# Slice 0 of wx loaded in one piece after the last rows' stores, instead of in three pieces around them

**Profile.** How to read it: one execution, slowest core, us unless ns; L and a number is a source line. 1 busy time by engine, 2 the same in 40 slices (tenths; PEclk the granted TensorE clock), 3 DMA queues, 4 the chain that set the end, 5 groups by cost and what they waited for, 6 DMA issues and landing times.

```text
span 1738.1 us, 37159 instructions
## 1 busy us (share of the span) xinstructions
PE 1619.0 (93%) x13831; PEld 1424.8 (82%) x13831; DVE 1226.7 (71%) x4026; ACT 1284.6 (74%) x2248; POOL 1289.5 (74%) x593
## 2 busy tenths in 40 slices
PE   3999999999999999999999999999999999897680
PEld 1888888888888888888888888888888888697680
DVE  6777777777777777777777777777777776696690
ACT  4777777777777777777777777777777777596680
POOL 6788888888888888988888888888888888400000
PEclk9999999999999999999999999999999999898895
DMA  5566667666666666666666666666666665589999
GB/s 179 171 228 212 206 214 229 204 203 218 228 215 207 212 228 203 209 214 228 217 208 209 227 215 200 211 228 222 206 207 226 217 194 167 183 292 261 263 215 199
DMA packets 322470, 372.62 MB, mean 214 GB/s; under 512 B 79728, under 2 KB 284272, under 8 KB 301168
## 3 DMA queue, kind: packets, MB, share of 16 engines
q1 hardware_dynamic: 316896, 335.23, 58.4%
q0 software_dynamic: 4240, 33.56, 9.3%
q10 hardware_dynamic: 1152, 1.45, 0.2%
HBM read 222.70 MB, written 135.30 MB: 206 GB/s over the span
## 4 chain that ended last, share of the span: by engine, by line
PE 84%; ACT 7%; DMA 3%; DVE 2%; POOL 0%; issue 0%; DVEq 0%; ACTq 0%; SPq 0%
PE gate_ps L451 57%; PE s_ps L429 19%; ACT slices L758 5%; PE q_ps L471 5%; PE p_ps L464 3%; DMA out<-slices 2%; DMA slices<-wx_scratch 1%; ACT extra L753 1%; PE gate_ps L539 0%; DVE slices L939 0%; DMA slices<-xt 0%; ACT gate_ps L690 0%; ACT slices L671 0%; DVE slices L893 0%; DVE slices L892 0%
## 5 line engine op out<-in xcount | busy, mean ns | idle before, releaser
L451 PE MATMUL gate_ps<-slices 128*128 128x256 f16 x9120 | 1112.8, 273 | 4.8 <-ACT gate_ps L679 4.8
L451 PEld LDWEIGHTS gate_ps<-slices 128*128 128x128 f16 x9120 | 892.9, 98 | 136.3 <-ACT gate_ps L679 5.8
L429 PE MATMUL s_ps<-slices 128*128 128x256 f16 x3048 | 418.6, 274 | 10.0 <-POOL slices L822 10.0
L690 ACT ACTIVATE gate_ps<-gate_ps,extra 128x512 f32<-128x512 f32 x384 | 287.1, 748 | 134.0 <-PE gate_ps L451 134.0
L790 POOL TENSOR_TENSOR slices<-slices 128x1024 f32<-128x1024 f32 x127 | 299.4, 2358 | 116.8 <-DMA slices<-stats_scratch 116.7
L429 PEld LDWEIGHTS s_ps<-slices 128*128 128x128 f16 x3048 | 298.9, 98 | 45.7 <-issue 10.0
L792 POOL TENSOR_TENSOR slices<-slices 128x1024 f32<-128x1024 f32 x127 | 299.8, 2361 | 10.0
L679 ACT COPY gate_ps<-s_ps 128x512 f32<-128x512 f32 x512 | 287.4, 561 | 0.1
L785 POOL TENSOR_TENSOR slices<-slices 128x16 f32<-128x16 f32 x66 | 191.4, 2900 | 99.5 <-DVE slices L951 99.5
L967 DVE TENSOR_TENSOR gate_ps<-gate_ps,extra 128x512 f32<-128x512 f32 x128 | 89.5, 699 | 153.8 <-ACT gate_ps L690 153.8
L962 DVE TENSOR_TENSOR extra<-gate_ps,extra 128x512 f32<-128x512 f32 x128 | 88.5, 691 | 123.7 <-ACT gate_ps L690 123.6
(11 more groups left out here) (127 smaller groups left out, 1956.6 us busy)
## 6 DMA issues: line engine op xcount, KB each, us to landing
slices<-stats_scratch SPq DMA_DIRECT2D x127, 1024.0 KB, 5.4
slices<-xt SPq DMA_DIRECT2D x64, 512.0 KB, 8.0
slices<-x SPq DMA_DIRECT2D x64, 512.0 KB, 3.8
x_scratch<-slices SPq DMA_DIRECT2D x64, 512.0 KB, 5.5
out<-slices SPq DMA_DIRECT2D x64, 448.0 KB, 4.7
out<-slices POOLq DMA_DIRECT2D x7, 4096.0 KB, 42.3
wx_scratch<-slices SPq DMA_DIRECT2D x64, 256.0 KB, 3.3
slices<-wx_scratch SPq DMA_DIRECT2D x4, 4096.0 KB, 16.3
```

The source lines that it names most:

```text
L429: last = nc.tensor.matmul(s_ps[k % 2][:, 0:HALF].rearrange("c (j b) -> c j b", b=GB), w, v, start=(n == 0), stop=(n == len(parts) - 1))
L451: last = nc.tensor.matmul(pairs(gate_ps[k][:, :], q), w, v, start=False, stop=(n == len(steps) - 1), skip_group_check=True)
L690: nc.scalar.activation(gate_ps[k][:, :], gate_ps[k][:, :], ACT.Sigmoid, bias=bias[:, b:b + 1], scale=unscale[:, b:b + 1]).then_inc(done, 1)
```

**Old kernel.**

| what | value |
|---|---|
| median time | 1739.66 us |
| profiled execution, its own time | 1739.78 us |
| its span | 1738.1 us |
| granted TensorE clock, mean | 0.973 of full |
| steps of slice 0 began, ended; of slice 1 ended | 1546.5, 1560.4; 1574.7 us |
| first add into out issued | 1554.1 us |
| last add into out issued | 1687.8 us |
| last rows' stores of 64 and 192 KB, median time to landing | 2.4 and 2.5 us |
| early loads of 1856 and 2048 KB, time to landing | 8.5 and 9.2 us |
| loads of 4096 KB x4, median to landing | 16.3 us |
| adds into out of 4096 KB x7, median to landing | 42.3 us |
| VectorE idle in the tail waiting for slice loads | 26.5 us, in two waits |

**Task.**

```python
x = x + conv_lstm(_ln_c(x), W_is, b_is, W_ss, b_ss)      # scan over the 64 rows
t = _to_tokens(x)
t = t + ffn(_ln_t(t), W, V, gamma, beta)

def ffn(x, W, V, gamma, beta):
    Wx = jnp.einsum('bti,hi->bth', x, W)
    flat = Wx.reshape(B * T, H)
    Wx = ((flat - mean(flat)) * rsqrt(var(flat) + 1e-5) * gamma + beta).reshape(B, T, H)
    def step(yt, wx_t):
        yt = sigmoid(wx_t + yt @ V.T)
        return yt, yt
    return swap(scan(step, zeros((B, H)), swap(Wx)))
```

**Modification.** Before, two early loads bring rows 0 to 31 and 32 to 60 of slice 0 while the last three rows are worked off, and the load in the loop brings the last three rows. After, the load in the loop brings all 64 rows, and the early loads and the waits that belong to them are gone.

```diff
             for half in range(2):
                 store_wx(row_two_before, half)
             store_x1(last_row)
-            sp.wait_ge(wx_out[0], 32 * (H - 3))
-            load_slice(0, 0, H // 2, early_in)
             for half in range(2):
                 store_wx(row_before, half, late_stage[0], late=True)
-            load_slice(0, H // 2, H - 3, early_in)
             for half in range(2):
                 store_wx(last_row, half, late_stage[1], late=True)
...
             sp.wait_ge(bn_done, 2 * H)
-            sp.wait_ge(early_in, 32)
             for ws in range(FIRST_KEPT):
...
-                load_slice(ws, 0 if ws else H - 3, H, slice_in)
+                load_slice(ws, 0, H, slice_in)
```

**Predicted.** The prediction took full transfer engines to bound the tail from the first add on: 1739.7 us plus 5.5 us, for 2.3 MB of slice 2's load falling behind that add, gave 1745.2 us, range 1741.0 to 1750.0.

**Effect.** New time over old: 1.0017, so close to no change.

| | before | after |
|---|---|---|
| median time, 20 runs each | 1739.43 us | 1742.55 us |
| range of the runs | 1738.27 to 1740.11 | 1741.93 to 1743.48 |
| ratio, 95% interval | | 1.0017 [1.0011, 1.0023] |
| profiled execution, its own time / span | 1739.78 / 1738.1 us | 1741.95 / 1740.2 us |
| loads of 4096 KB in the tail, median to landing | x4, 16.3 us | x5, 14.4 us |

The change costs 3.1 us. The spans of the two profiled executions differ by 2.1 us only: the one after (1741.95 us) is among the fastest of its 20, the one before (1739.78 us) lies above its median.

What follows compares the result with a forecast made beforehand.

Steps and rivals of the forecast that it cites:

- one term: Tail load chain: slice 2's load issued 5.4 us later, at 1551.6 instead of 1546.2 us, putting about 2.3 MB behind the first add.
- The transfers fill the tail: From the first add at 1554.1 us on, transfer engines are full; the end follows eight slices of adds plus loading still open.
- The gate: Before slice 0's load: last row's stores land in 2.5 us instead of 7.4, so it is issued near 1525.4, not 1530.6 us.
- the shift of the load chain: Loads of slices 0 to 2: slice 2's load is issued 5.4 us later, at 1551.6 instead of 1546.2 us.
- slice 1's 13.1 us: Head of the load chain: slice 0 whole takes as long as slice 1's load, about 13.1 us, landing at 1538.5 us.
- every microsecond of shift is paid in full: Slice 2's load to the end: 2.3 MB at 420 GB/s cost 5.5 us without a gap, passed on by slot reuse.
- The way named for the other side: Load chain: tighter packing, slice 0 in 11 us, shifts slice 2's load only 2 to 3 us; about 1742 us.
- a case that had been given 0.22: Whole kernel: time stays within 0.2% of before, chance 0.22; slower had 0.74, faster 0.04.

**Why the prediction was right in its direction and mechanism, and too large in one term.**

**What carried the change.** The main cause of the 3.1 us: slices are loaded one after the other, each when the last has landed, and slice 2's load went out 3.0 us later (1549.2 instead of 1546.2 us), because slice 0 whole took 12.3 us where its last three rows had taken 2.5, while the chain of loads began only 6.9 us earlier. That put more of its bytes behind the first add into out at 1554.0 us (from 1500 to 1555 us 1.1 MB less was moved than before), where the transfer engines have no room left until the end. It was shown from both sides. With the three loads of slices 0 to 2 issued at once in the changed kernel, each with a semaphore of its own and nothing else altered, the time fell from 1742.55 to 1739.05 us, the level of the kernel before. With 2048 KB more loaded in the tail, for which no computation waits, the kernel before rose by 5.1 us (1739.45 to 1744.59), while its last add was issued only 0.6 us later.

**The transfers fill the tail, and compute does not set its end.** Predicted, and right: from the first add to the end the span is adds and loads. As an estimate from the rates, eight slices of adds at 215 GB/s take 156 us, the loads of slices 3 and 4 at 420 GB/s 20 us, and the rest of slice 2's load some 3 us: 179 of the 184.0 us from the first add to the end of the kernel before. The 2.1 MB of the extra load cost 5.1 us, which is 411 GB/s, near the 419 to 431 GB/s that chained loads alone move here in stretches without a gap.

**The gate.** The prediction said that the last rows' stores stood behind the second early load (1856 KB, which it rounded to 2 MB) and would land in about 2.5 us without it. Right: the wait for them fell from 7.4 to 2.2 us. With only the first early load left out, and the second kept in front of these stores, the wait stayed at 7.6 us and the time rose by 4.0 us to 1743.49; with only the second left out it fell to 2.2 us and the time was unchanged, 1739.22 us. This is why leaving out both (+3.1 us) costs no more than leaving out the first alone (+4.0 us).

| early loads kept | gate: first load of the loop issued | slice 2's load issued | slice 3's load issued | median |
|---|---|---|---|---|
| both (before) | 1530.6 us | 1546.2 us | 1579.4 us | 1739.43 us |
| first only | 1523.8 us | 1544.1 us | 1577.7 us | 1739.22 us |
| second only | 1530.1 us | 1550.2 us | 1583.2 us | 1743.49 us |
| none (after) | 1523.7 us | 1549.2 us | 1582.4 us | 1742.55 us |

**The step that missed: the shift of the load chain, 5.4 us predicted, 3.0 us measured.** Two sizes in it were off. The gate was put at 1525.4 us and opened at 1523.7: the stores themselves were issued earlier (by 1521.3 us, not 1522.9). 0.4 us of this is the gap between them and the stores of the row before, in which the issue of the early load (0.54 us) no longer stood (0.22 instead of 0.63 us); 0.4 us is that their three issues were shorter (1.49 us in all instead of 1.87); and 0.8 us is that the stores of the row before already went out earlier in this execution (1518.16 instead of 1519.00 us), of which 0.5 us was there ahead of the change's first edit. With the landing that makes 1.7 us. The last of these parts, the 0.8 us, about half of the 1.7, looks like luck rather than an effect of the change: in the run with three loads issued at once, which has no early load either, the stores of the row before went out at 1519.39 us and the gate opened at 1524.9 us, near the predicted 1525.4. Slice 0 whole was given slice 1's 13.1 us and took 12.3: another 0.8 us. 5.4 less 1.7 less 0.8 is 2.9. The prediction kept the issue times of the old trace and moved only the landing; an instruction that goes also frees its issuer.

**From the shift to the end.** Predicted: every microsecond of shift is paid in full, 5.5 us. In the medians it was: 3.0 us of shift cost 3.1 us, and 4.0 us, with the first early load alone left out, cost 4.0. Of the profiled executions before and after the spans differ by 2.1 us. For a load that comes earlier than before the rule fails: with only the second early load left out slice 2's load went out 2.1 us earlier, and the time did not fall. The profiled executions show it when they are counted from the first add, which leaves out what happened ahead of it:

| kernel | slice 2 landed after the first add | slice 3's load issued after the first add | end of the span after the first add |
|---|---|---|---|
| second early load alone left out | 3.4 us | 24.8 us | 184.8 us |
| after, three loads issued at once | 3.4 us | 24.2 us | 184.3 us |
| before | 5.2 us | 25.3 us | 184.0 us |
| after | 9.6 us | 28.4 us | 186.2 us |
| first early load alone left out | 11.4 us | 29.0 us | 187.1 us |

As far as these runs show, there is nothing to gain once slice 2 lands within about 5 us of the first add.

**Range and other side.** The time, 1742.55 us, lay in the range of 1741.0 to 1750.0, low in it. The way named for the other side was the right one in kind: it had a shift of 2 to 3 us and a time of about 1742. It named faster loads as the reason; slice 0's did come in faster (12.3 us), but more of the difference was the earlier gate, part of it luck. It also called such a time no measurable loss, and the loss was measurable: the slowdown, 0.17%, is clear of zero, but its middle lies inside 0.2%, a case that had been given 0.22 against 0.74 for more.

**What to carry to other kernels.**

A prefetch is worth what it takes out of the stretch where transfers are full, less what it holds back in the queue that it shares: 1856 KB issued before the last stores held them for 5 us and brought nothing (1739.22 us without it), while 2048 KB issued into an idle stretch were worth 3.3 us (1742.55 us without them too). When loads are chained, each waiting for the last, look first at the gaps of the chain: issuing three at once made up for all the early loading. And when an instruction is taken out of a queue, move the issues behind it too, not only the landings.

**What the runs showed of the hardware.**

Small stores behind a large load in the same queue wait for it: the last row's stores of 64, 192 and 256 KB landed 2.2, 2.5 and 2.8 us after their issue in the kernel after, and 7.8, 8.0 and 8.3 us after it in the kernel before, behind 1856 KB. With the first early load alone left out, a load of 192 KB issued right behind one of 2048 KB landed after 7.4 us, and in the kernel before, alone, after 2.5 us. The two lines are the DMA issues of the run without the first early load (size, median us to landing) of the stretch from 1526 us on:

```profile
slices<-wx_scratch SPq DMA_DIRECT2D x1, 2048.0 KB, 7.3
slices<-wx_scratch SPq DMA_DIRECT2D x1, 192.0 KB, 7.4
```

The Trainium skill, page "DMA: Bandwidth & Descriptors", section "Queues, rings and completion order", has each transfer engine consume the descriptors (the entries that describe a transfer) of a queue's ring in order; the landing times of the 192 KB, 7.4 us behind the larger load and 2.5 us alone, agree with that.

Adds into out run at 215 GB/s over long stretches (211 to 221 over 5 us), with the transfer engines' busy share at 1.03, half the rate of a plain load (419 to 452 GB/s over 5 us). By these rates a slice that costs 10 us to load costs 19.5 us to add. Loads issued at once moved 419 to 452 GB/s from 1530 to 1555 us without a gap, while a chained load of 4096 KB took 12.3 to 13.2 us from its issue to its landing ahead of the adds, 2 to 3 us more than its bytes at 420 GB/s. The first add brings a short dip before it reaches its rate: 147 and 167 GB/s over five microseconds where slice 2 landed 3.4 us after the add's issue. In the kernel before, where it landed 5.2 us after, the same five microseconds moved 272 GB/s.
